# Order of the preparation work in the first LSTM sweeps of a recurrent block on eight cores

### What is the reference?

```python
xz = jnp.einsum('ntd,dk->ntk', x, Wx) + b
def step(carry, xz_t):
    prev_h, prev_c = carry
    z = xz_t + prev_h @ Wh
    ai, af, ao, ag = jnp.split(z, 4, axis=1)
    i, f, o = sigmoid(ai), sigmoid(af), sigmoid(ao)
    g = jnp.tanh(ag)
    next_c = f * prev_c + i * g
    next_h = o * jnp.tanh(next_c)
    return ((next_h, next_c), next_h)
# h0 is the row of cond_1024, c0 = 0; the GRU has cond @ C + b as a constant of its gates
```

### Which lines change?

GpSimd makes the identity and its bf16 copy ahead of most other memsets. VectorE splits the biases partly before the first step and partly in steps 0 and 1, and the pieces of preparation are put on other steps and, within a step, between the product and the scan. TensorE adds the biases of a chunk one step earlier, multiplies the cond rows in steps 19 to 21, the first token's exact product in steps 7, 22 and 23, and does 8 warming matmuls for 7 at the start and 3 more in step 2.

```diff
--- before.py
+++ after.py
@@ -226,7 +226,6 @@
         warm_ready, warm_set = sem("warm_ready"), sem("warm_set")
         pool_step, consts_ready = sem("pool_step"), sem("consts_ready")
         setup_step = sem("setup_step")
-        lstm_bias_ready = sem("lstm_bias_ready")
 
 
         stage_sems = []
@@ -323,16 +322,9 @@
                 eng.br(done)
             nc.switch_bb(done)
 
-        WH_PART0, WH_NEG, WH_REST, WH_PART1, WH_PART2 = 1, 3, 5, 6, 8
-        BIAS_SUM, BIAS_MEAN, WV, BIAS_ALL, BIAS_SPLIT = 10, 12, 13, 14, 18
-        GU_PART0, GU_NEG, X_LNB, GU_REST, GU_PART1, GU_PART2, U_NEG = 19, 20, 21, 22, 23, 24, 25
-
-        def split_bias(eng, link, src, rest, parts):
-
-            link(eng.tensor_copy(parts[:, :], src[:, :]))
-            link(eng.tensor_tensor(rest[:, :], src[:, :], parts[:, :], ALU.subtract))
-            link(eng.tensor_copy(parts[0:64, :], rest[0:64, :]))
-            link(eng.tensor_tensor(parts[0:32, :], rest[0:32, :], parts[0:32, :], ALU.subtract))
+        BIAS_REST, LSTM_BIAS, WH_PART0, WH_NEG, WH_REST, WH_PART1, WH_PART2 = 3, 5, 6, 7, 9, 10, 12
+        BIAS_SUM, BIAS_MEAN, WV, BIAS_ALL, BIAS_SPLIT = 14, 16, 17, 18, 22
+        GU_PART0, GU_NEG, X_LNB, GU_REST, GU_PART1, GU_PART2, U_NEG = 23, 24, 25, 26, 27, 28, 29
 
         @block.sync
         def _(sp):
@@ -376,18 +368,19 @@
 
             pool.memset(ident[:, :], 0.0).then_inc(pool_step, 1)
             pool.memset(warm_rhs[:, :], 0.0).then_inc(warm_ready, 1)
+            pool.wait_ge(pool_step, 1)
+            pool.affine_select(out=ident[:, :], in_=ident[:, :], compare_op=ALU.not_equal, fill=1.0, base=0,
+                               pattern=[[-1, 128]], channel_multiplier=1).then_inc(pool_step, 1)
             for x in l_d + g_d + g_rough + [l_h, g_h]:
                 pool.memset(x[:, 0:1], 0.0)
             for x in l_rough:
                 pool.memset(x[:, 0:2], 0.0)
+            pool.wait_ge(pool_step, 2)
+            pool.tensor_copy(ident16[:, :], ident[:, :]).then_inc(consts_ready, 1)
+            pool.memset(neg_half[:, :], -0.5)
             pool.memset(cond_rows[:, :, :], 0.0)
             pool.memset(mask[:, :], 1.0 / float(D * SPAN) ** 0.5).then_inc(pool_step, 1)
-            pool.wait_ge(pool_step, 2)
-            pool.affine_select(out=ident[:, :], in_=ident[:, :], compare_op=ALU.not_equal, fill=1.0, base=0,
-                               pattern=[[-1, 128]], channel_multiplier=1).then_inc(pool_step, 1)
             pool.wait_ge(pool_step, 3)
-            pool.tensor_copy(ident16[:, :], ident[:, :]).then_inc(consts_ready, 1)
-            pool.memset(neg_half[:, :], -0.5)
 
             pool.affine_select(out=mask[:, :], in_=mask[:, :], compare_op=ALU.is_ge, fill=0.0, base=0,
                                pattern=[[1, WIDE]], channel_multiplier=-1).then_inc(pool_step, 1)
@@ -572,8 +565,10 @@
             dve.wait_ge(x16_ready, 2)
             dve.tensor_scalar(x16_neg[:, :], x16[:, :], -1.0, None, ALU.mult).then_inc(x16_neg_ready, 1)
             dve.wait_ge(small_in, 16)
-            split_bias(dve, link, bias, bias_rest, bias_parts)
-            dve.drain().then_inc(lstm_bias_ready, 1)
+            dve.tensor_copy(cond16[:, :], cond).then_inc(prep_step, 1)
+            dve.tensor_copy(bias_parts[:, :], bias).then_inc(prep_step, 1)
+            dve.wait_ge(prep_step, 2)
+            dve.tensor_tensor(bias_rest[:, :], bias, bias_parts[:, :], ALU.subtract).then_inc(prep_step, 1)
 
             def lstm(k0, n, rough=0, beside={}):
                 for s in range(n + LAG):
@@ -608,6 +603,8 @@
                             dve.tensor_tensor(l_all_d[:, i, :], l_h[:, i * CH:(i + 1) * CH],
                                               l_rough[(rough - 1) % 3][:, i * CH + 1:(i + 1) * CH + 1],
                                               ALU.subtract).then_inc(l_all_d_ready, 1)
+                    if s in beside:
+                        beside[s]()
                     if s < n:
 
                         dve.wait_ge(l_ig_ready, s + 1)
@@ -616,26 +613,35 @@
                         dve.tensor_tensor_scan(l_c[:, j * CH:(j + 1) * CH], ifo[:, j, 1, :], ig[:, j, :],
                                                l_c[:, j * CH - 1:j * CH] if j else 0.0, ALU.mult,
                                                ALU.add).then_inc(l_c_ready, 1)
-                    if s in beside:
-                        beside[s]()
 
 
             def prep(ins):
                 ins.then_inc(prep_step, 1)
+
+            def bias_second():
+                dve.wait_ge(prep_step, BIAS_REST)
+                prep(dve.tensor_copy(bias_parts[0:64, :], bias_rest[0:64, :]))
+
+            def bias_third():
+                dve.wait_ge(prep_step, BIAS_REST + 1)
+                prep(dve.tensor_tensor(bias_parts[0:32, :], bias_rest[0:32, :], bias_parts[0:32, :], ALU.subtract))
 
             def wh_rounded():
                 dve.wait_ge(wh_in, 16)
                 prep(dve.tensor_copy(wh_parts[:, 0, :], wh[:, :]))
+
+            def wh_negative():
                 dve.wait_ge(prep_step, WH_PART0)
-                prep(dve.tensor_copy(cond16[:, :], cond))
                 prep(dve.tensor_scalar(wh_neg[:, :], wh_parts[:, 0, :], -1.0, None, ALU.mult))
 
             HALVES = [slice(0, 2 * D), slice(2 * D, 4 * D)]
 
-            def wh_left():
-                dve.wait_ge(prep_step, WH_PART0)
-                for at in HALVES:
+            def wh_left(half):
+
+                def step():
+                    at = HALVES[half]
                     prep(dve.tensor_tensor(wh_rest[:, at], wh[:, at], wh_parts[:, 0, at], ALU.subtract))
+                return step
 
             def wh_second():
                 dve.wait_ge(prep_step, WH_REST)
@@ -712,9 +718,9 @@
                 dve.wait_ge(x_in, 16)
                 prep(dve.tensor_scalar(x_lnb[:, :], xT, lnb, None, ALU.add))
 
-            PREPARE = {1: wh_rounded, 2: wh_left, 3: wh_second, 4: wh_third(0), 5: wh_third(1), 7: value_sum, 8: bias_sum,
-                       10: means, 12: centred, 21: all_biases, 22: bias_step(0), 23: bias_step(1), 24: bias_step(2),
-                       25: bias_step(3)}
+            PREPARE = {0: bias_second, 1: bias_third, 2: wh_rounded, 3: wh_negative, 4: wh_left(0), 5: wh_left(1),
+                       7: wh_second, 9: wh_third(0), 11: wh_third(1), 13: value_sum, 14: bias_sum, 15: means, 17: centred,
+                       22: all_biases, 23: bias_step(0), 24: bias_step(1), 25: bias_step(2), 26: bias_step(3)}
             PREPARE_GRU = [gu_first, gu_negative, x_and_lnb], [gu_left, gu_second, gu_third, u_negative]
 
             def attention(beside=((), ())):
@@ -989,6 +995,8 @@
                 mm(l_pre(j, g), wx[:, at], xT[:, tokens])
                 mm(l_pre(j, g), wx16[:, at], x16_neg[:, tokens])
 
+            FIRST_EXACT_AT, COND_AT = [7, 22, 23, 23], [19, 20, 21]
+
             def lstm(k0, n, rough=0):
                 for s in range(n):
                     k, j = k0 + s // NCH, s % NCH
@@ -1005,6 +1013,9 @@
                             for g in range(4):
                                 ins = mm(l_pre(j, g), wx16[:, g * D:(g + 1) * D], x16[:, lo:lo + CH], start=(g == 0))
                             ins.then_inc(l_pre_ready, 1)
+                            if j == 2:
+                                for _ in range(3):
+                                    mm(ps[:, G_BANK, CH:512], warm_rhs[:, 0:128], warm_rhs[:, CH:512], start=True)
                         else:
                             gate_biases(j, start=True)
                             if s == 0:
@@ -1015,31 +1026,35 @@
                             ins.then_inc(l_pre_ready, 1)
                     elif k <= rough:
 
-                        if k == 1:
-
-                            pe.wait_ge(l_g_ready, s + 1 - NCH)
-                            pe.wait_ge(l_ifo_ready, s + 1 - NCH)
-                            if j == 0:
-                                pe.wait_ge(lstm_bias_ready, 1)
-                            gate_biases(j)
-                            if j == 0:
-                                pe.wait_ge(prep_step, WH_NEG)
-                                for g in range(4):
-                                    mm(l_pre(0, g)[:, 0:1], wh_parts[:, 0, g * D:(g + 1) * D], cond16[:, :])
-                        if k == 4 and j:
-
-                            if j == 1:
+                        if s == NCH:
+                            pe.wait_ge(l_g_ready, 1)
+                            pe.wait_ge(l_ifo_ready, 1)
+                            pe.wait_ge(prep_step, LSTM_BIAS)
+                            gate_biases(0)
+                            pe.wait_ge(prep_step, WH_PART0)
+                            for g in range(4):
+                                mm(l_pre(0, g)[:, 0:1], wh_parts[:, 0, g * D:(g + 1) * D], cond16[:, :])
+                        if k == 1 and j < NCH - 1:
+
+                            pe.wait_ge(l_g_ready, s + 2 - NCH)
```

(23 more changed lines are left out.)

### Where does the old version spend its time?

The page is one execution under the profiler, slowest core; times in us unless marked ns, Lnnn a source line. Parts: engine busy times, 40 slices in busy tenths (PEclk is TensorE's granted clock), DMA queues, the critical chain, the costliest instruction groups (busy, mean ns, idle before and its releaser), DMA issues.

```text
span 138.4 us, 3657 instructions; the slowest of 8 cores (137.3 to 138.4 us)
## 1 busy us (share of the span) xinstructions
PE 117.1 (85%) x1128; PEld 88.0 (64%) x1128; DVE 123.6 (89%) x509; ACT 109.0 (79%) x449; POOL 10.3 (7%) x37
## 2 busy tenths in 40 slices
PE   5568999897787879999959888988888888999990
PEld 2257999696343446896926444866766766767980
DVE  1989899999999999994699999999999999998761
ACT  4366899988889887754799999989999998785640
POOL 7600000000000000002580000000000000000000
PEclk9996899999999999999995999999999999999998
DMA  4463960000000000000000000000000000000001
GB/s 115 135 217 91 346 189 2 5 0 5 2 0 0 0 5 2 0 5 0 2 0 0 0 7 0 0 2 5 2 0 0 0 5 2 0 2 0 5 2 31
DMA packets 2472, 4.10 MB, mean 30 GB/s; under 512 B 136, under 2 KB 1552, under 8 KB 2448
## 3 DMA queue, kind: packets, MB, share of 16 engines
q1 hardware_dynamic: 2304, 3.74, 8.9%
q10 hardware_dynamic: 144, 0.08, 0.2%
HBM read 3.76 MB, written 0.07 MB: 28 GB/s over the span
## 4 chain that ended last, share of the span: by engine, by line
PE 41%; DVE 32%; issue 12%; ACT 11%; POOL 2%; DVEq 1%; POOLq 0%
PE ps L959 40%; DVE g_new L788 8%; DVE l_d L603 4%; DVE g_d L808 3%; DVE l_ig L596 3%; DVE g_rough L798 3%; DVE g_rh L779 2%; ACT g_rz L508 2%; ACT g_rz L506 2%; DVE l_h L591 2%; ACT g_cand L498 2%; ACT g_keep L509 2%; DVE l_c L616 1%; ACT l_ifo L461 1%; DVE pick_gate L566 1%
## 5 line engine op out<-in xcount | busy, mean ns | idle before, releaser
L461 ACT ACTIVATE l_ifo<-ps 128x384 f32<-128x384 f32 (+1 forms) x52 | 25.0, 482 | 0.0
L454 ACT ACTIVATE l_g<-ps 128x128 f32<-128x128 f32 (+1 forms) x52 | 14.4, 278 | 9.3 <-PE ps L959 6.6
L506 ACT ACTIVATE g_rz<-ps 128x128 f32<-128x128 f32 (+1 forms) x64 | 18.0, 282 | 4.0 <-PE ps L959 1.7
L616 DVE TENSOR_TENSOR_SCAN l_c<-l_ifo,l_c,l_ig 128x128 f32<-128x128 f32 (+1 forms) x39 | 18.6, 476 | 0.7
L498 ACT ACTIVATE g_cand<-ps 128x128 f32<-128x128 f32 (+1 forms) x64 | 18.5, 289 | 0.4 <-PE ps L959 0.2
L959 PE MATMUL ps<-warm_rhs 128*128 128x384 bf16 (+1 forms) x67 | 17.5, 365 | 1.5 <-POOL warm_rhs L378 1.5
L509 ACT ACTIVATE g_keep<-ps 128x128 f32<-128x128 f32 (+1 forms) x64 | 18.3, 286 | 0.0
L508 ACT ACTIVATE g_rz<-ps 128x128 f32<-128x128 f32 (+1 forms) x64 | 17.8, 278 | 0.2 <-PE ps L959 0.2
L459 ACT ACTIVATE l_tc<-l_c 128x128 f32<-128x128 f32 (+1 forms) x52 | 15.8, 304 | 0.6 <-DVE l_c L616 0.6
L788 DVE TENSOR_TENSOR g_new<-g_rz,g_cand 128x128 f32<-128x128 f32 (+1 forms) x64 | 15.9, 248 | 0.4 <-ACT g_cand L498 0.4
L959 PE MATMUL ps<-g_d,gu_parts 128*128 128x128 bf16 x64 | 11.4, 224 | 3.8 <-DVE g_d L808 0.6
(11 more groups left out here) (182 smaller groups left out, 289.8 us busy)
## 6 DMA issues: line engine op xcount, KB each, us to landing
w<-in_W SPq DMA_DIRECT2D x1, 1024.0 KB
rest<-in_rest SPq DMA_DIRECT2D x1, 768.0 KB, 4.6
wx_x<-in_wx_x SPq DMA_DIRECT2D x1, 320.0 KB, 3.3
wh<-in_Wh SPq DMA_DIRECT2D x1, 256.0 KB, 2.7
wx_x<-in_wx_x SPq DMA_DIRECT2D x1, 192.0 KB, 3.4
small<-in_small ACTq DMA_DIRECT2D x1, 79.5 KB, 3.5
out<-sums SPq DMA_DIRECT2D x1, 64.0 KB, 2.6
w<-in_W SPq DMA_DIRECT2D x1, 0.5 KB
```

The lines of the kernel that those rows point to most:

```text
L454: act.activation(cell[:, j, :], l_pre(j, 3), ACT.Tanh).then_inc(l_g_ready, 1)
L461: act.activation(ifo[:, j, :, :].rearrange("p g t -> p (g t)"), l_pre(j, 0, 3), ACT.Sigmoid).then_inc(l_ifo_ready, 1)
L506: act.activation(rz[:, j, 0, :], g_pre(j, 0), ACT.Sigmoid).then_inc(g_r_ready, 1)
L616: dve.tensor_tensor_scan(l_c[:, j * CH:(j + 1) * CH], ifo[:, j, 1, :], ig[:, j, :], l_c[:, j * CH - 1:j * CH] if j else 0.0, ALU.mult, ALU ...
```

### What were the times without the change?

| what | value |
|---|---|
| time, median of 3 runs | 140.13 us (139.99 to 140.18) |
| the profiled execution | 140.2 us, its span 138.4 us on the slowest core |
| spans of the 8 cores | 137.3 to 138.4 us |
| PE (TensorE matmul) busy | 117.1 us, 85% |
| DVE (VectorE) busy | 123.6 us, 89% |
| ACT (ScalarE) busy | 109.0 us, 79% |
| POOL (GpSimd) busy | 10.3 us, 7% |
| mean granted TensorE clock, by core | 0.972 to 0.988 |
| chain that ended last | PE 41%, DVE 32%, issue 12%, ACT 11%, POOL 2% |

### What did the forecast say?

The prediction took the identity-bound start, then VectorE's work per step, to bound the first six LSTM sweeps; 0.5 + 0.2 + 0.4 + 0.5 = 1.6 us off 140.1 gave 138.5 us, range 137.6 to 139.6.

### What happened to the run time?

Run time went down by 0.72%.

| | before | after |
|---|---|---|
| time, median of 15 runs | 140.13 us (139.85 to 140.32) | 139.06 us (138.62 to 139.79) |
| ratio | 1 | 0.9928, 95% interval 0.9913 to 0.9943 |
| the profiled execution | 140.2 us, span 138.4 us | 138.9 us, span 137.2 us |
| spans of its 8 cores | 137.3 to 138.4 us | 135.5 to 137.2 us |
| over many runs: fastest core of any run | 137.3 us | 135.4 us |

The last three rows use all eight spans of each run (24 of before, 15 of after), and so do the medians further down. One run, of the change with the expert weights fetched late, took 144.35 us with the four cores of one die at a mean granted clock of 0.81 to 0.82, and is left out everywhere. The three rows hold the core of the case: a typical core became 1.8 us faster and the time, which is the slowest of eight plus 1.8 us, only 1.07 us. The forecast was 138.5 us in 137.6 to 139.6.

A forecast was written before the change was run, and what follows sets the result against it.

The forecast's parts named there:

- the wrong sign: First six LSTM sweeps: preparation in front of the scans was said to add 0.4 us to the chain, as a loss.
- Place of the pieces: LSTM steps: preparation put in front of the scans adds 0.4 us to the chain, counted only towards a slower result.
- the adverse case: Second 3.4 us stretch at clock 0.52, TensorE sets the step: 1.7 us per stretch plus 0.4 us, 140.6 us; slower 0.06.
- Identity first: Start: select for the bf16 identity moves from 2.53 to near 1.55 us; the first product gains 0.5 us.
- Bias split: Front of the first step: half the split leaves it, saving linked waits and the drain, about 0.2 us.
- the wait of 1.25 us for the negated weights: TensorE in the early LSTM steps no longer waits 1.25 us for these weights; no separate gain in the sum.
- Spread of the preparation: From 14.4 to 17.0 us VectorE idles 0.52 us; 0.4 us of that should go, little from 11.0 to 14.4 us.
- First-token and cond products: From 22 to 30 us VectorE idles 0.78 us, mostly behind TensorE's extra products; spreading them gives 0.5 us.
- Nothing behind it changes: Everything after the first six LSTM sweeps (24 steps) was taken to keep its time, no gain or loss.
- A second stretch at half clock: Granted clock falls to 0.52 for another 3.4 us; TensorE's work takes about twice as long, 1.7 us lost per stretch.
- four terms of this forecast: Gains in the first six LSTM sweeps: start 0.5, bias operations 0.2, preparation 0.4, extra TensorE products 0.5 us; sum 1.6 us.

### Why was the prediction right in its range and wrong in its reasons?

The measured gain is 1.07 us (140.13 to 139.06 us) where 1.6 us was forecast; 139.06 lies inside 137.6 to 139.6 us. The total came out near for reasons that are not the forecast's, and that is luck. The main cause of the gain is one that the forecast priced with the wrong sign. Each piece of weight or bias preparation, which stood behind the scan, now stands between VectorE's product i*g and the scan that reads it. A kernel that differs only by these pieces standing behind the scan took 141.26 us instead of 139.14 us, and its fastest core 136.6 instead of 135.3 us: 1.3 us, 14 entries of 0.09 us in the mean. (On two cores of its profile TensorE also stopped, for 1.04 and 1.58 us, in the way told below, which can account for the other 0.8 us of the time.) What keeps much of it from the time is that the eight cores no longer arrive together: the fastest core fell from 137.3 to 135.4 us, the slowest of a run, in the mean, only from 138.3 to 137.3 us.

- **Place of the pieces, priced at plus 0.4 us in the adverse case and at nothing in the sum.** This is the main step that failed. The forecast took VectorE's idle time to be all that could be won, and read a stretch in which it was busy for 3.30 of 3.40 us as full. But the time from the product's start to the scan's, 0.25 us, holds about 0.12 us in which no other operation starts though another one could; the product's own 0.22 us, counted as busy, cover most of it. A piece of 0.42 us that stands there makes the step 0.11 us shorter than behind the scan (0.93 instead of 1.04 us from `l_rough` to `l_rough`).
- **Identity first, 0.5 us "whole".** Failed. Put alone into the kernel before, it gave 139.87 for 140.01 us, ratio 0.999 (0.997 to 1.001), while the fastest core gained 0.6 us. With the old order put back into the change the time was 138.96 us. In the change's profile VectorE's masks end at 4.56 us and the input lands between 4.0 and 5.0 us by core; a core that has it at 5.0 us starts by it (first product at 6.89 us instead of 6.2 to 6.4 us), and the forecast took one core's 4.2 us for all.
- **Bias split, 0.2 us, and the wait of 1.25 us for the negated weights.** With the split whole again ahead of the first step, and TensorE waiting for the negated weights: 139.08 us, no change. The first product came 0.3 us later and steps 0 to 4 took 0.3 us less. The forecast was right to give the wait nothing, and 0.2 us too much to the split.
- **Spread of the preparation, 0.4 us from the idle time of 14.4 to 17 us.** Nothing: with the pieces on their old steps, but between product and scan, 139.14 us and a fastest core of 135.3 us for 135.4 us. Steps 0 to 4 lengthen by 0.75 us and steps 4 to 16 shorten by 0.86 us.
- **First-token and cond products, 0.5 us.** The size was right for a core: 0.53 us on steps 16 to 24, 0.6 us on the fastest core's span. The time did not show it (139.00 us with them put back). In the profile with them put back no core stopped in the way told next, so a stop that went may have offset them; one profile can't settle that.
- **"Nothing behind it changes".** It did. From the 48th step to the end every core takes about 0.4 us longer, 84.1 to 84.6 us for 83.6 to 84.1 us, nearly all of it in two stretches of the GRU (0.14 and 0.27 us); no run took that apart. And on some cores TensorE now stops in its own instruction stream, 0.56 and 1.10 us in the profile of the change, and resumes 1.3 to 1.5 us after a 16 KB packet of instructions has landed. With the expert weights, among which that packet travelled, fetched later, all eight cores had it by 16.6 us and none stopped. The slowest core's mean was then 137.0 us instead of 137.3 us. This 0.3 us is within the scatter of the times (138.67 us, five runs), so its size is not settled. The kernel without the added warming matmuls, with the weights at their usual time, had the packet by 17.5 us and no stop either.
- **A second stretch at half clock, as the adverse case.** It did not come, and the first one was on no core of the change's profile. Before, it had cost 0.6 us on five cores: steps 4 to 8 took 4.49 us with it and 3.88 us without. On one core of the kernel whose preparation stood on its old steps between product and scan it came again and cost 1.14 us (4.66 for 3.52 us), where the forecast priced a stretch at 1.7 us. From 8.5 to 11 us, ahead of the dip, TensorE was busy 1.09 of 2.50 us before the change and 2.50 of 2.50 us with it, on core 6 (the figure behind the stretch's length; the clock is the eighth):

```profile
8.50:11.00 2.50, 1.09 (x15) 0.91 (x15) 2.43 (x11) 1.95 (x7) 0.00 (x0) 1.00 0.62 258
...
8.50:11.00 2.50, 2.50 (x40) 2.46 (x40) 2.32 (x10) 2.19 (x8) 0.00 (x0) 1.00 0.65 270
```

But core 2 before the change had the same 1.09 us and no dip, and with GpSimd's new order alone the dip was on one core of eight. So it is not shown that the change removes it, nor how much of the 1.07 us that is: one core with the dip is enough to set the time.

Put together, from core 3 before, without the dip, to core 6 after: the first product starts 1.05 us earlier, steps 0 to 48 take 45.13 us for 46.32 us, and the rest takes 84.09 us for 83.64 us. That is 1.79 us, 137.38 to 135.59 us of span. Against the fastest core's 1.9 us, the time's 1.07 us leaves 0.8 us with the slowest core. Late input, slow matmuls in the first steps and the stop were each found on slow cores; how the 0.8 us divides among them is not shown. Inside the 48 steps, steps 24 to 32 take 8.18 instead of 7.85 us, also with the preparation behind the scan. The last piece of the later bias split now falls in step 26, one of the two steps that grew; no run took that apart.

The Trainium skill says in "Runtime: NRT & Kernel Launch", section "Instruction fetch mechanics", that a sequencer fetches its instructions in 16 KiB blocks over a DMA queue of its own, and that the cost is mostly hidden. The trace agrees on the block (one packet of 16 KB on queue q8); in the change's profile the cost is not hidden on the two cores where it lands at 20.6 us or later.

The Trainium skill's page "VectorE: DVE Perf Modes", section "The DRAIN you can't avoid", says that a semaphore between chained operations costs nothing extra. The trace differs for short ones: 0.25 us from the product's start to that of the scan, which waits for it, and 0.13 us between two products of which the second waits for nothing, at 0.22 us of duration. The measurement decides here.

### What carries over to other kernels?

Where an engine's next operation reads what it has just written, put independent work between the two: that was worth about 0.1 us a time here, with operations of 0.2 to 0.4 us, and the busy row does not show it. With eight cores and the slowest as the metric, look at the start of every core: a gain on the path that stands behind a transfer goes to the cores whose data came early. And undo the parts one by one before believing a sum: of the four terms of this forecast two were worth nothing on any core and two were worth 0.5 to 0.6 us on a core and did not show in the time, and yet its total was near.

### What did the runs show of the hardware?

- TensorE stopped for 0.2 to 1.6 us at one place of its program on some cores. In the nine stops of over 0.5 us it went on 1.3 to 1.5 us after a 16 KB instruction packet had landed, as at 21.08 and 22.55 us, 20.64 and 22.05 us, 21.37 and 22.78 us, 22.40 and 23.70 us. No profile of a kernel whose packet had landed by 17.5 us on all cores had a stop. Why the packet is asked for late on some cores is open.
- On some cores TensorE was slow from its first products at 5.1 to 5.8 us: fp32 matmuls of two passes took 0.64 to 0.77 us instead of 0.44 us, while the granted clock of the stretch was reported as 1.00. On 55 of 56 cores with the added warming that was over by 7.3 us. It lasted to 8.7 us or later on one of them, on two of eight cores of the change without the warming, on two of the kernel before, on one of it with GpSimd's new order alone, and on seven of it with only the weights' fetch late. It cost 0.65 us (steps 0 to 4 at 4.36 for 3.71 us) in the change without the warming, and nothing in the kernel before (4.63 us with and without).
- Before the change the granted clock fell to half on five of eight cores of the profiled run, beginning at 11.1 to 11.9 us, and not on the other three, two of which had been slow from 5.8 us to about 9 us.
- The first part of the input landed up to 1.6 us apart on the cores of one execution (4.0 and 5.7 us with the later products not spread).
